# Second norm moved beside the experts of the first feed-forward, query windows issued first in the edge pass, switch rows cleaned in expert order

## The edit

The norm of the second graph layer and its scatter now run inside the stage of the first experts: VectorE measures and scales group c while group c+1 is multiplied, ScalarE takes the square roots between its ReLUs, and only the last group's norm follows the experts. The loads of the weights of the tables, the sorted list of node numbers and the zeroing of agg_dram are issued there too, by SyncE; the loops over groups on ScalarE and VectorE are unrolled. In the pass over the edges SyncE issues the first query windows without a wait, the keys after them, and VectorE clears aggT after its third step. In the switch stage each row carries its share (the router's probability) as a 257th column through buf_dram; scaling by it and the cleaning of not-a-number and infinite values are done by VectorE on each expert's slots before they are stored, and the last stage only gathers, multiplies by 0 or 1 and adds, tile by tile, and stores each group in two transfers.

```diff
--- before.py
+++ after.py
...
@@ -1071,9 +1071,12 @@
         outs = [g for g in order if g[0] == "o"]
         NH, NO = len(hidden), len(outs)
         HB, OB = 4, 4
+        ROOT_AT = 5 * 2 * FH + 3
 
         ids, away, nothing = sb("ids", [TP, NT], I32), sb("away", [P, SORTED], I32), sb("nothing", [P, D])
+        xn, std = sb("f_xn", [TP, NT, D]), sb("f_std", [TP, NT])
         filled, drawn, named = (s.sem("f_" + n) for n in ("filled", "drawn", "named"))
+        measured, summed, root, inverse, normed, sent, ahead = (s.sem("f_" + n) for n in ("measured", "summed", "root", "inverse", "normed", "sent", "ahead"))
 
         @block.gpsimd
         def _(pool):
@@ -1081,17 +1084,34 @@
             pool.memset(away[:, :], NOWHERE).then_inc(drawn, 1)
             pool.memset(nothing[:, :], 0.0).then_inc(drawn, 1)
             pool.wait_ge(drawn, 3)
-            pool.wait_ge(filled, 16 * 2)
+            pool.wait_ge(filled, 16 * 3)
             for n in range(NT):
                 pool.indirect_dma_start(out=s.node_dram, out_offset=bass.IndirectOffsetOnAxis(ap=s.slot[:, n:n + 1], axis=0), in_=ids[:, n:n + 1],
                                         in_offset=None).then_inc(named, 16)
+            for t in range(NT):
+                pool.wait_ge(normed, t + 1)
+                pool.indirect_dma_start(out=s.xs_dram, out_offset=bass.IndirectOffsetOnAxis(ap=s.slot[:, t:t + 1], axis=0), in_=xn[:, t, :],
+                                        in_offset=None).then_inc(sent, 16)
             pool.wait_ge(named, 16 * NT)
+            pool.wait_ge(sent, 16 * NT)
 
         @block.sync
         def _(sp):
             sp.wait_ge(drawn, 3)
             sp.dma_start(s.node_dram.rearrange("(p k) o -> p (k o)", p=P), away[:, :]).then_inc(filled, 16)
             sp.dma_start(s.xs_dram.rearrange("(p k) n -> p k n", p=P), nothing[:, :].unsqueeze(1).to_broadcast([P, SORTED, D])).then_inc(filled, 16)
+            sp.dma_start(s.agg_dram[0:P * NT].rearrange("(p t) n -> p t n", p=P), nothing[:, :].unsqueeze(1).to_broadcast([P, NT, D])).then_inc(filled, 16)
+            for n, name in enumerate(("q", "k", "v")):
+                for y in range(TYPES):
+                    sp.dma_start(s.wqkv[:, :, y, n * D:(n + 1) * D], a[f"L1_gnn_{name}_linears"][y].rearrange("(f p) n -> p f n", p=P)).then_inc(ahead, 16)
+            for h in range(HEADS):
+                at = DK * (h % 2)
+                sp.dma_start(s.rel[at:at + DK, 0, h // 2, :, :], a["rel_attT"][:, h].rearrange("r e d -> e r d")).then_inc(ahead, 16)
+                sp.dma_start(s.rel[at:at + DK, 1, h // 2, :, :], a["L1_gnn_relation_msg"][:, h].rearrange("r d e -> d r e")).then_inc(ahead, 16)
+                sp.dma_start(s.pri[at:at + DK, (h // 2) * RELS:(h // 2 + 1) * RELS], a["priT"][h:h + 1, :].broadcast_to([DK, RELS])).then_inc(ahead, 16)
+            sp.wait_ge(named, 16 * NT)
+            sp.dma_start(s.node[:, :], s.node_dram.rearrange("(k p) o -> p (k o)", p=P), allow_slow_non_contiguous=True).then_inc(ahead, 16)
+            sp.wait_ge(ahead, 16 * (3 * TYPES + 3 * HEADS + 1))
 
         @block.tensor
         def _(pe):
@@ -1123,26 +1143,48 @@
 
         @block.scalar
         def _(act):
+            def deviation(c):
+                group = slice(c * GT, (c + 1) * GT)
+                act.wait_ge(summed, (c + 1) * GT)
+                act.activation(std[:, group], s.mv[:, group, 1], ACT.Sqrt, bias=s.eps[0:TP, :]).then_inc(root, 1)
+
             act.wait_ge(w_in, 16 * (3 * EX + 3))
             act.sem_inc(ev, HB)
-            with act.Fori(0, NT // GT) as c:
+            for c in range(NG):
                 for n, (_, layer, e, m, q) in enumerate(hidden):
                     at, size = cuts[q]
                     act.wait_ge(mm, c * NH + n + 1)
                     to = (h1 if layer == 0 else h2)[:, e % 2, m, at:at + size]
                     act.activation(to, s.bank[n % HB][:, 0:size], ACT.Relu, bias=b[layer][:, e * FH + m:e * FH + m + 1]).then_inc(ev, 1)
+                    if c and n == ROOT_AT:
+                        deviation(c - 1)
+            deviation(NG - 1)
 
         @block.vector
         def _(dve):
+            def measure(c):
+                for t in range(c * GT, (c + 1) * GT):
+                    dve.bn_stats(s.stats[:, t, :], s.x[:, t, :]).then_inc(measured, 1)
+                for t in range(c * GT, (c + 1) * GT):
+                    dve.wait_ge(measured, t + 1)
+                    dve.bn_aggr(s.mv[:, t, :], s.stats[:, t, :]).then_inc(summed, 1)
+
+            def scale(c):
+                group = slice(c * GT, (c + 1) * GT)
+                dve.wait_ge(root, c + 1)
+                dve.reciprocal(s.rstd[:, group], std[:, group]).then_inc(inverse, 1)
+                dve.wait_ge(inverse, c + 1)
+                for t in range(c * GT, (c + 1) * GT):
+                    dve.tensor_scalar(xn[:, t, :], s.x[:, t, :], s.mv[:, t, 0:1], s.rstd[:, t:t + 1], ALU.subtract, ALU.mult).then_inc(normed, 1)
+
             dve.sem_inc(oa, OB)
             dve.wait_ge(w_in, 16 * (3 * EX + 3))
-            with dve.Fori(0, NT // GT) as c:
-                wait_own(dve, s, oa, c * NO + OB)
-                dve.tensor_copy(gate_now[:, :, :], gate[:, bass.ds(c * GT, GT), :]).then_inc(gc, 1)
-                wait_own(dve, s, gc, c + 1)
+            for c in range(NG):
+                dve.wait_ge(oa, c * NO + OB)
+                dve.tensor_copy(gate_now[:, :, :], gate[:, c * GT:(c + 1) * GT, :]).then_inc(gc, 1)
+                dve.wait_ge(gc, c + 1)
                 for no, (_, e, k) in enumerate(outs):
-                    to = s.x[:, bass.ds(c * GT + k, 1), :].rearrange("p t n -> p (t n)")
-
+                    to = s.x[:, c * GT + k, :]
                     if no >= GT:
                         dve.wait_ge(oa, c * NO + (no - GT + 1 + OB))
                     dve.scalar_tensor_tensor(out=to, in0=b3[:, e, :], scalar=gate_now[:, k, e:e + 1], in1=to, op0=ALU.mult, op1=ALU.add).then_inc(biased, 1)
@@ -1150,6 +1192,13 @@
                     dve.wait_ge(biased, c * NO + no + 1)
                     dve.scalar_tensor_tensor(out=to, in0=s.bank[HB + no % OB][0:TP, 0:D], scalar=gate_now[:, k, e:e + 1], in1=to,
                                              op0=ALU.mult, op1=ALU.add).then_inc(oa, 1)
+                    if c and no == GT - 1:
+                        measure(c - 1)
+                    if c and no == 2 * GT - 1:
+                        scale(c - 1)
+            dve.wait_ge(oa, NG * NO + OB)
+            measure(NG - 1)
+            scale(NG - 1)
 
...
-        xn, std = sb("xn", [TP, NT, D]), sb("std", [TP, NT])
-        w, rel, pri = sb("wqkv", [P, FH, TYPES, W3]), sb("rel", [P, 2, FH, RELS, DK]), sb("pri", [P, FH * RELS])
-        node = sb("node", [P, SORTED], I32)
+        w, rel, pri, node = s.wqkv, s.rel, s.pri, s.node
...
@@ -1284,31 +1330,20 @@
 
         @block.sync
         def _(sp):
-            for n, name in enumerate(("q", "k", "v")):
-                for y in range(TYPES):
-                    sp.dma_start(w[:, :, y, n * D:(n + 1) * D], a[f"L1_gnn_{name}_linears"][y].rearrange("(f p) n -> p f n", p=P)).then_inc(w_in, 16)
-            sp.dma_start(node[:, :], s.node_dram.rearrange("(k p) o -> p (k o)", p=P), allow_slow_non_contiguous=True).then_inc(w_in, 16)
-            for h in range(HEADS):
-                at = DK * (h % 2)
-                sp.dma_start(rel[at:at + DK, 0, h // 2, :, :], a["rel_attT"][:, h].rearrange("r e d -> e r d")).then_inc(w_in, 16)
-                sp.dma_start(rel[at:at + DK, 1, h // 2, :, :], a["L1_gnn_relation_msg"][:, h].rearrange("r d e -> d r e")).then_inc(w_in, 16)
-                sp.dma_start(pri[at:at + DK, (h // 2) * RELS:(h // 2 + 1) * RELS], a["priT"][h:h + 1, :].broadcast_to([DK, RELS])).then_inc(w_in, 16)
+            def draw(t):
+                sp.dma_start(x_rows[:, t % 3, :], s.xs_dram[t * P:(t + 1) * P, :]).then_inc(x_in[t % 3], 16)
+
+            for t in range(3):
+                draw(t)
             sp.wait_ge(z, 1)
             for n in range(2):
-                sp.dma_start(q_dram[N + n * TP:N + (n + 1) * TP, :], tab[0:TP, 0, 0, 0, :]).then_inc(w_in, 16)
-            sp.wait_ge(sorted_in, 16 * NT)
-            for t in range(SORTED):
-                if t >= 3:
-                    sp.wait_ge(x_turned, t - 2)
-                sp.dma_start(x_rows[:, t % 3, :], s.xs_dram[t * P:(t + 1) * P, :]).then_inc(x_in[t % 3], 16)
+                sp.dma_start(q_dram[N + n * TP:N + (n + 1) * TP, :], tab[0:TP, 0, 0, 0, :]).then_inc(cleared, 16)
+            for t in range(3, SORTED):
+                sp.wait_ge(x_turned, t - 2)
+                draw(t)
 
         @block.gpsimd
         def _(pool):
-            for t in range(NT):
-                pool.wait_ge(normed, t + 1)
-                pool.indirect_dma_start(out=s.xs_dram, out_offset=bass.IndirectOffsetOnAxis(ap=s.slot[:, t:t + 1], axis=0), in_=xn[:, t, :],
-                                        in_offset=None).then_inc(sorted_in, 16)
```

(152 more changed lines are left out.)

53 lines of the change are left out of this document (12 added, 41 removed).

## The computation

```python
x = x + _L0_gnn_ref(_layernorm(x), edges, ...)      # five gated rounds over 53125 edges
x = x + _L0_ffn_ref(_layernorm(x)[None], ...)[0]    # 6 experts, top 2, three layers of 256
x = x + _L1_gnn_ref(_layernorm(x), ..., node_type_4, edge_type_8, src, dst)
x = x + _L1_ffn_ref(_layernorm(x)[None], ...)[0]    # switch, 8 experts, capacity

def _L1_gnn_ref(h, ...):
    k, q, v = (_typed_matmul(h, W, node_type) ...)            # by node type, 4 heads of 64
    q_att, v_msg = einsum(q, relation_att), einsum(v, relation_msg)
    score = sum(q_att[etype, col_idx] * k[row_idx]) * (relation_pri[etype] / SQRT_DK)
    alpha = segment_softmax(score, col_idx)
    agg = segment_sum(alpha * v_msg[etype, row_idx], col_idx)
    return sigmoid(skip)[node_type] * _typed_matmul(agg, a_linears, node_type)

def _L1_ffn_ref(h, ...):
    C = ceil(1.25 * T / E)
    buf = zeros((E, C, D)).at[idx, pos_safe].set(x, mode='drop')
    ybuf = relu(buf @ w1 + b1) @ w2 + b2
    y_tok = ybuf[idx, min(pos, C - 1)] * (prb * kept)[:, None]
    return nan_to_num(y_tok, nan=0.0, posinf=10000.0, neginf=-10000.0)
```

## The kernel as it stood

| what | value |
|---|---|
| median of 3 runs | 4476.8 us (4473.59 to 4476.99) |
| profiled execution, its own time | 4469.06 us |
| its span | 4467.3 us |
| mean granted TensorE clock | 0.934 of full speed |
| PE / DVE / ACT / POOL busy | 85% / 33% / 19% / 24% |
| HBM traffic | 457.27 MB read, 131.93 MB written |

### One profiled run, no edit

One profiled execution on the slowest core, in us unless ns is written; L12 is line 12 of the kernel. 1 busy time (PEld: TensorE's weight loads), 2 busy tenths in 40 slices (PEclk: granted clock), 3 DMA queues, 4 the chain that ended last, 5 costly groups with the idle time before them and its releaser, 6 DMA issues. The chain is left out here.

```text
span 4467.3 us, 43732 instructions
## 1 busy us (share of the span) xinstructions
PE 3809.3 (85%) x13451; PEld 2278.4 (51%) x13451; DVE 1491.5 (33%) x3448; ACT 856.8 (19%) x2436; POOL 1057.5 (24%) x1026
## 2 busy tenths in 40 slices
PE   6678989999999999999999699959958888665793
PEld 3444544545455545555555377744436767533462
DVE  6762011011101010111011533344458898845004
ACT  2100011000101100111000233313324444302221
POOL 4777730000000000000000020022257777401103
PEclk9888999999999999999999799979979999876896
DMA  7784232332132323322332110025578888513222
GB/s 240 258 300 156 82 64 94 103 103 96 66 106 94 103 83 104 102 93 73 116 111 80 60 34 0 0 75 237 243 252 281 281 286 281 173 37 98 84 94 77
DMA packets 377706, 582.86 MB, mean 130 GB/s; under 512 B 78177, under 2 KB 327331, under 8 KB 374322
## 3 DMA queue, kind: packets, MB, share of 16 engines
q1 hardware_dynamic: 262854, 354.26, 23.8%
q0 software_dynamic: 62688, 174.03, 11.6%
q10 hardware_dynamic: 52033, 52.89, 3.9%
HBM read 457.27 MB, written 131.93 MB: 132 GB/s over the span
## 5 line engine op out<-in xcount | busy, mean ns | idle before, releaser
L785 PE MATMUL bank<-a_ring,hr 128*128 128x448 f32 (+1 forms) x2100 | 815.8, 550 | 77.6 <-DMA a_ring<-a_dram 74.7
L785 PEld LDWEIGHTS bank<-a_ring,hr 128*128 128x128 f32 (+1 forms) x2100 | 403.7, 194 | 483.5 <-issue 469.5
L699 DVE SCALAR_TENSOR_TENSOR g_scratch<-bank,b_hh,g_scratch 128x448 f32<-128x448 f32 x70 | 47.9, 684 | 1614.0 <-PE bank L810 1614.0
L785 PE MATMUL bank<-a_ring,x 128*128 128x448 f32 (+1 forms) x1400 | 533.8, 542 | 2.9 <-ACT x L492 2.9
L1530 POOL DMA_INDIRECT c_rows<-kv_dram,c_idx x416 | 451.7, 1086 | 153.2 <-issue 126.2
L423 POOL DMA_INDIRECT a_dram<-wt,addr x416 | 409.6, 985 | 190.7 <-issue 117.5
L1171 POOL MEMSET k_ones<- 125x125 f32 x1 | 0.2, 204 | 1898.1 <-ACTq L1157 1898.1
L785 PEld LDWEIGHTS bank<-a_ring,x 128*128 128x128 f32 (+1 forms) x1400 | 265.0, 190 | 267.4 <-issue 263.5
L810 PE MATMUL bank<-hT,w_hh 128*128 128x448 f32 x840 | 350.6, 540 | 2.9 <-DVE g_scratch L703 2.9
L1754 PE MATMUL bank<-c_sel,c_msg 128*128 128x128 f32 x1664 | 228.3, 294 | 62.9 <-DVE c_msg L1646 60.8
L1754 PEld LDWEIGHTS bank<-c_sel,c_msg 128*128 128x128 f32 x1664 | 208.5, 204 | 87.0 <-issue 52.3
(11 more groups left out here) (374 smaller groups left out, 4618.6 us busy)
## 6 DMA issues: line engine op xcount, KB each, us to landing
a_ring<-a_dram SPq DMA_DIRECT2D x140, 1120.0 KB
c_q_win<-q_dram SPq DMA_DIRECT2D x416, 128.0 KB
a_dram<-zero_row SPq DMA_DIRECT2D x7, 5600.0 KB, 19.6
a_ring<-a_dram ACTq DMA_DIRECT2D x35, 1120.0 KB
said<-kw_dram SPq DMA_DIRECT2D x37, 512.0 KB, 5.5
x_w<-in_L_ffn_w_dram SPq DMA_DIRECT2D x16, 1024.0 KB
g_scratch<-kw_dram SPq DMA_DIRECT2D x19, 512.0 KB, 5.1
a_virt<-a_dram ACTq DMA_DIRECT2D x7, 1300.0 KB
```

Of the source, the lines that this page charges most:

```text
L785: mm = pe.matmul(agg_bank[n % 2][f][:, 0:CH], hr[l % 2][0:m, t, f * P:(f + 1) * P], ring[0:m, (n * KGS + g) % AG, t % KG, :], start=(t == ...
```

## Timing with the edit

The kernel now needs 1.1% less time.

The changed kernel takes 4427.16 us (median of five runs, 4423.08 to 4433.93) against 4476.8 us. The ratio is 0.9891 with a 95% interval of 0.9881 to 0.9902, so it is faster by about 49 us. Its profiled execution has a span of 4425.4 us against 4467.3 us, 41.9 us less.

A forecast was written before the change was run, and what follows sets the result against it. The prediction took the kernel to be held where one engine works while others wait, with the edge pass paced by GpSimd's gathers. Gains 32 + 17 + 17 less 12 give 54 us, so 4423 us, range 4406 to 4440 us.

The forecast's parts named there:

- the first two terms: Gains of about 32 us between first experts and sorted rows, and about 17 us at the edge pass's start.
- Head of the tables: Experts' last addition to first read of sorted rows: 47.7 us falls to some 16 us, removing about 32 us.
- Start of the pass over the edges: Earlier first message removes GpSimd's 19.75 us wait for a slot after its 32nd gather: about 17 us gained.
- End: Last store starts some 6 us after the last gather, GpSimd's issues no longer stretched by VectorE: about 17 us less.
- Given back: Losses of 12 us: cleaning about 3, share copies about 6, square roots, table loads and unrolled expert loops about 3.
- The copies of the share: ScalarE copy ahead of each of 32 turned tiles in the switch stage, 0.2 us each, costing about 6 us.
- the threat of a slower stage: Switch experts: seven cleaning steps outlast TensorE's 3.4 us tiles; with no edge-pass gain, 4490 us; chance of slower 0.02.

## Review

### Why the prediction was right, though most of its terms were off by a few microseconds

The main cause of the 49 us is the norm and above all the row of scatters, which no longer stand alone between the first feed-forward's experts and the tables. Putting the norm and its 25 scatters back between them, with everything else changed, gave 4458.9 us against 4427.2 us, and its trace shows 46.0 us from the experts' last addition to the first read of sorted rows, where the changed kernel has 16.7 us and the kernel before 47.2 us. The early loads of weights are not the cause: they stayed early in that run.

The forecast was 4423 us, from gains of 32, 17 and 17 us and 12 us given back, 54 us in all. The three places of the gain were the right ones. That the total came so close is in part luck. By the traces the stages gained 47.4 us: the first two terms were 4.6 and 4.9 us too large and 6.4 us of losses had no term, while the end gave 3.7 us more and 5.6 us less was given back. Step by step:

- **Head of the tables, 32 us.** The stretch to the first read went from 47.2 to 16.7 us, that is 30.5 us, where 16 us had been said to remain. Of the 16.7 us the last group's norm is 3.4 us (5 had been said), the five scatters 7.2 us (7.5), and landing and barrier 6.1 us (3 to 4). The forecast called the old stretch nearly all scatters; 25 of them at 1.5 us are 37.5 of 47.7 us. What the forecast did not have is a wait behind it: the two stores that clear spare query rows were moved behind the first reads, and ScalarE waited for them until 2990.64 while TensorE had its rows turned from 2986.63 on. Up to the first scatter of queries the gain is 27.4 us.
- **Start of the pass over the edges, 17 us.** Here the size was wrong. It was taken as nearly the whole of GpSimd's wait for a slot (19.75 us, after its 32nd gather). The wait is gone, but from the first to the last gather the pass went from 597.6 to 585.5 us, 12.1 us. The ring has 32 slots, and the first is freed by the first messages. TensorE's first product with a window came 25.6 us sooner, but the first messages only 12.9 us: they were complete 58.6 us after the first gather before and 45.8 us after it in the changed kernel. GpSimd in turn needed 46.6 us to issue its 32 gathers instead of 39.9 us, so a part of its wait vanished only because it was itself slower. The 33rd gather comes 46.9 us after the first, before it was 59.6 us; the difference, 12.7 us, is the gain. From there on both kernels run at the same pace (384 gathers in 538 and 539 us, at 281 GB/s in both).
- **What took the rest of that gain.** The clearing of aggT, 5.5 us on VectorE, was moved from the start of the pass to behind its third step. There it stands between the first product and the first messages, and beside it one gather's issue took 7.01 us instead of 0.95. With the clearing, the keys and the windows in the old order again, but no zeroing in the pass, the windows came 9.3 us after the first gather, and still the first messages were complete after 44.7 us, no issue among the first 32 took more than 1.35 us, and the pass took 586.8 us. Three kernels with one and the same pass differ by 3.1 us there, so the new order by itself shows no gain. Early windows with the clearing at its old place were not tried.
- **Why the windows had been late.** The forecast did not say what had made them late. With the old order but without the zeroing in front of it the pass took 586.8 us, nearly the full gain; with the zeroing in front again, 599.9 us. The 3.3 MB zeroing was issued in 0.57 us and then blocked SyncE's queue: the four small loads behind it took 12.79 us to issue, against 1.73 us without it, and with the zeroing placed behind the first windows the next load took 8.29 us instead of 0.33. The place matters, for holding back the windows to the same moment without any zeroing cost 17.5 us; and the bytes have a smaller share of their own, since the zeroing placed behind the first windows made the pass 6.9 us longer, though by the 8.29 us some of that can be the block again. How the gain divides exactly between the two stays open.
- **End, 17 us.** It was 20.7 us: the 25 gathers of results take 38.4 us instead of 42.5, and what follows them 8.0 us instead of 24.6. The forecast that GpSimd's issues are no longer stretched by VectorE holds: beside the old cleaning one issue took up to 2.07 us, now none takes more than 1.46 us, and with the old switch stage put back one took 1.96 us.
- **Given back, 12 us.** It was 6.4 us. Cleaning before the last store costs 3.0 us, as said. The copies of the share cost 0.4 us for each expert and 3 us in all, half of what was said: one lasts 0.19 us, but the copy behind it starts 0.10 us after it began, so only 0.1 us is added. The experts of the first feed-forward are 0.3 us longer, where 3 us had been set aside. The seven cleaning steps on VectorE take about 3.45 us for each tile, just TensorE's own pace there (VectorE idles 0.15 to 0.27 us ahead of most tiles), so the threat of a slower stage did not come true, if narrowly: with the old switch stage put back the part from its last scatter on was 9.7 us longer.
- **Not in the forecast.** The first two experts of the switch stage took 4.6 us longer up to their first output product. Of these, 3.5 us come after the first turned rows, and most of them go with the clock: TensorE had idled for 54 to 55 us in both kernels, and then the granted clock was 0.84 of full speed on average in the changed kernel, between its two levels of 1.2 and 2.4 GHz, against 0.90 before. This part took between 33.5 and 36.5 us in the six kernels with the new switch code, and 32.9 and 33.0 us in the two with the old. With keys, windows and clearing of the pass in their old order, and the new switch code, the clock there was 0.90 again and the part took 33.7 us. So most of the 3.5 us goes with the clock, and under 1 us with the new code. The other 1.1 us lie between the last scatter and the first turned rows: 9.7 to 10.0 us in every kernel with the 257th column, 8.8 and 8.6 us in the two without it. The reason was not looked for. Two stretches without a term are 1.3 and 0.5 us longer, within the scatter.

The rows of the two cleaning schemes beside each other. First the timeline of the kernel before, where it gathers the results and cleans them:

```profile
4416.74 1.49 DVE L2354 SCALAR_TENSOR_TENSOR o_infinite<-o_number,o_infinite 125x1280 f32<-125x1280 f32 x1
4417.35 1.97 POOL L2321 DMA_INDIRECT o_rows<-y_dram,slot_out  x1 [0.31 <-issue]
4417.88 2.11 ACT L2362 ACTIVATE o_rows<-o_rows,keep 125x256 f32<-125x256 f32 x5 [5.38 <-DMA o_rows<-y_dram,slot_out]
```

and that of the changed kernel in the switch experts, for the last tile:

```profile
4371.31 0.42 DVE L2313 TENSOR_TENSOR x_y<-bank,x_b 105x256 f32<-105x256 f32 x1
4371.89 0.35 DVE L2315 TENSOR_SCALAR x_y<-x_y,x_share 105x256 f32<-105x256 f32 x1 [0.15 <-DVE x_y L2313]
...
4374.16 0.44 DVE L2326 COPY_PREDICATED x_y<-x_infinite,x_clipped 105x256 f32<-105x256 int32 x1
4374.69 0.37 SPq L2229 DMA_DIRECT2D y_dram<-x_y  x1
```

Before, a group of five tiles waited for its last gather and then went through some 9 us of VectorE's work, the last group after all else had ended, and a gather's issue beside it took 1.97 us. Now 3.0 us of cleaning lie between the end of the last bias (4371.73) and the last store, and the rest is hidden behind TensorE.

The page "SBUF — State Buffer" of the Trainium skill, in its section on SBUF's two separate sides, says that GpSimd cannot write the descriptors of its own DMAs while VectorE holds the port pair that the two share, as it does in a two-port performance mode. The traces agree in kind: an issue took up to 2.07 us beside the old cleaning, whose operations are long and go from SBUF to SBUF, and 1.21 us in most issues of the changed kernel. The page "ScalarE: Activation LUTs" of the Trainium skill says in its section on table sets that cheap functions such as the ReLU are in every set. The trace agrees: with four square roots between its ReLUs and a fifth behind them, ScalarE loads one table in the whole stage (1.28 us, at 2690.99) and none on the way back.

### What to carry to other kernels

Where one engine works through a row of transfers alone between two stages, let all but the last share of them run beside the stage before: here five scatters of 25 remained, and 30 of the 47 us went. When a stall at the start of a stage is to be removed, ask what its removal starts earlier: the gain is the distance by which the next piece of work comes sooner (12.7 us for the 33rd gather), not the stall (19.75 us), and a piece of work moved out of the way (here a clearing of 5.5 us) may land on the new path. And look at what stands ahead of a small urgent load in its queue: a large transfer that costs 0.57 us to issue can hold those behind it for 10 us and more.

### What the runs showed of the hardware

A large transfer holds up the issue of those behind it in the same engine's queue. Behind a zeroing of 3.3 MB four loads of keys (32 KB in all, an estimate from 64 rows of 128 floats) took 12.79 us to issue on SyncE's queue, against 1.73 us without it. In another kernel a single load of query rows behind the same zeroing took 8.29 us, against a median of 0.33 us.

One of GpSimd's issues can be held for microseconds, and full queues are an unlikely reason. In the changed kernel one took 7.01 us between many of 0.95 us. The DMA engines were busy 38% of that time, against 98% in the 13 us before it, and in a kernel where windows and gathers ran together as well none of the first 32 took more than 1.35 us. What stands beside it is the clearing of aggT on VectorE, 5.50 us long. In all four kernels that have it beside these gathers behind the third step, one issue took 7.01 to 8.02 us and ended 1.35 to 1.36 us after the clearing. But the same clearing near the start of the pass, beside issues of 0.94 to 0.97 us, held none of them. What has to come together is open.

A copy of a single column on ScalarE, 0.19 us long, costs only 0.1 us ahead of another copy, since the two overlap in the records.
